# Block products of the query projection: their sums and splits moved to GpSimd, the products reordered, scores waiting per head, key columns turned

## The diff under test

The sums of weight and row blocks and both parts of their split are made by GpSimd alone: each sum is computed twice, once into the raw tile and once into the rounded tile, and GpSimd subtracts them. Before, ScalarE made the rounded copy, and the low part came from VectorE (weights) or GpSimd (rows). The sixth and seventh product change places and banks: `s4*b22` goes into bank 3 once the second running sum is made, `a22*-t4` into bank 0 comes last. VectorE makes the two running sums before it normalises head 1, and the four quarters end in another order (head 0 is complete before head 1). TensorE's wait for all quarters is taken apart: the first value block no longer waits for them, the context of head 0 waits for the fifth step of the sums, and the second value block waits for the last quarters. Scores of a head wait for the queries of that head only; the wait for the bank of head 1's queries stands ahead of the keys. ScalarE writes the key columns in turned order (`j s` in place of `s j`), and the transpose of the probabilities reads its rows in order instead of with a stride of four.

```diff
@@ -1563,49 +1562,60 @@
                 ins.then_inc(bo_added, 1)
 
             def weight_sums(C):
-                i, n = C.wq, C.ws * 4
+                i, n = C.wq, C.ws * 10
+                a11, a12 = sq[:, 0:2, 0:P], sq[:, 2:4, 0:P]
+                a21, a22 = sq[:, 0:2, P:2 * P], sq[:, 2:4, P:2 * P]
                 gp.wait_ge(wq_in, 16 * (i + 1))
-                gp.tensor_tensor(ws_raw[:, 0], sq[:, 0:2, P:2 * P], sq[:, 2:4, P:2 * P], ALU.add).then_inc(ws_sum, 1)
-                gp.wait_ge(ws_sum, n + 1)
-                gp.tensor_tensor(ws_raw[:, 1], ws_raw[:, 0], sq[:, 0:2, 0:P], ALU.subtract).then_inc(ws_sum, 1)
-                gp.wait_ge(ws_sum, n + 2)
-                gp.tensor_tensor(ws_raw[:, 2], sq[:, 2:4, 0:P], ws_raw[:, 1], ALU.subtract).then_inc(ws_sum, 1)
-
-            def weight_sum_in_place():
-                gp.tensor_tensor(wq_raw[:, 0:2, P:2 * P], sq[:, 0:2, 0:P], sq[:, 0:2, P:2 * P], ALU.subtract).then_inc(ws_sum, 1)
+                gp.tensor_tensor(ws_raw[:, 0], a21, a22, ALU.add).then_inc(ws_step, 1)
+                gp.tensor_tensor(ws[0][:, 0], a21, a22, ALU.add).then_inc(ws_step, 1)
+                gp.wait_ge(ws_step, n + 1)
+                gp.tensor_tensor(ws_raw[:, 1], ws_raw[:, 0], a11, ALU.subtract).then_inc(ws_step, 1)
+                gp.tensor_tensor(ws[0][:, 1], ws_raw[:, 0], a11, ALU.subtract).then_inc(ws_step, 1)
+                gp.wait_ge(ws_step, n + 3)
+                gp.tensor_tensor(ws_raw[:, 2], a12, ws_raw[:, 1], ALU.subtract).then_inc(ws_step, 1)
+                gp.tensor_tensor(ws[0][:, 2], a12, ws_raw[:, 1], ALU.subtract).then_inc(ws_step, 1)
+                gp.wait_ge(ws_step, n + 6)
+                gp.tensor_tensor(ws[1][:], ws_raw[:], ws[0][:], ALU.subtract).then_inc(ws_step, 1)
+
+            def weight_sum_in_place(C):
+                a11, a21 = sq[:, 0:2, 0:P], sq[:, 0:2, P:2 * P]
+                hi, lo, raw = [t[:, 0:2, P:2 * P] for t in (wq[0], wq[1], wq_raw)]
+                gp.tensor_tensor(raw, a11, a21, ALU.subtract).then_inc(ws_step, 1)
+                gp.tensor_tensor(hi, a11, a21, ALU.subtract).then_inc(ws_step, 1)
+                gp.wait_ge(ws_step, C.ws * 10 + 9)
+                gp.tensor_tensor(lo, raw, hi, ALU.subtract).then_inc(ws_step, 1)
 
             def row_sums(C):
-                n, h, quad = (C.stage * 2 + C.quad) * 4, C.h, C.quad
+                n, h, quad = (C.stage * 2 + C.quad) * 11, C.h, C.quad
                 gp.wait_ge(lh_dve, C.ln * 2 + 2)
                 gp.wait_ge(lh_act, C.ln * 2 + 2)
                 if C.stage == 0:
                     gp.wait_ge(c_split, 2)
                 if C.stage == 2:
                     gp.wait_ge(out_done, 32)
+                b11, b12 = lt[:, 0:2, 0:HALF], lt[:, 0:2, HALF:QT]
+                b21, b22 = lt[:, 2:4, 0:HALF], lt[:, 2:4, HALF:QT]
                 one, two = t12_raw[h][:, quad, 0], t12_raw[h][:, quad, 1]
-                gp.tensor_tensor(one, lt[:, 0:2, HALF:QT], lt[:, 0:2, 0:HALF], ALU.subtract).then_inc(t_sum, 1)
-                gp.wait_ge(t_sum, n + 1)
-                gp.tensor_tensor(two, lt[:, 2:4, HALF:QT], one, ALU.subtract).then_inc(t_sum, 1)
-                gp.wait_ge(t_sum, n + 2)
-                gp.tensor_tensor(t4_raw[:, quad], lt[:, 2:4, 0:HALF], two, ALU.subtract).then_inc(t_sum, 1)
-
-            def row_sum_in_place(C):
-                at = C.quad * QT + HALF
-                gp.tensor_tensor(h_raw[:, 0:2, at:at + HALF], lt[:, 2:4, HALF:QT], lt[:, 0:2, HALF:QT], ALU.subtract).then_inc(t_sum, 1)
+                gp.tensor_tensor(one, b12, b11, ALU.subtract).then_inc(t_step, 1)
+                gp.tensor_tensor(t12[h][0][:, quad, 0], b12, b11, ALU.subtract).then_inc(t_step, 1)
+                gp.wait_ge(t_step, n + 1)
+                gp.tensor_tensor(two, b22, one, ALU.subtract).then_inc(t_step, 1)
+                gp.tensor_tensor(t12[h][0][:, quad, 1], b22, one, ALU.subtract).then_inc(t_step, 1)
+                gp.wait_ge(t_step, n + 3)
+                gp.tensor_tensor(t4_raw[:, quad], b21, two, ALU.subtract).then_inc(t_step, 1)
+                gp.tensor_tensor(t4[0][:, quad], b21, two, ALU.subtract).then_inc(t_step, 1)
 
             def rows_lo(C):
-                n, h, quad = (C.stage * 2 + C.quad) * 3, C.h, C.quad
-                gp.wait_ge(t_sum, (C.stage * 2 + C.quad) * 4 + 3)
-                gp.wait_ge(t_hi, n + 1)
-                gp.tensor_tensor(t12[h][1][:, quad], t12_raw[h][:, quad], t12[h][0][:, quad], ALU.subtract).then_inc(t_split, 1)
-                gp.wait_ge(t_hi, n + 2)
-                gp.tensor_tensor(t4[1][:, quad], t4_raw[:, quad], t4[0][:, quad], ALU.subtract).then_inc(t_split, 1)
-
-            def row_lo_in_place(C):
-                at = C.quad * QT + HALF
-                gp.wait_ge(t_hi, (C.stage * 2 + C.quad) * 3 + 3)
-                gp.tensor_tensor(h2[1][:, 0:2, at:at + HALF], h_raw[:, 0:2, at:at + HALF], h2[0][:, 0:2, at:at + HALF],
-                                 ALU.subtract).then_inc(t_split, 1)
+                n, h, quad, at = (C.stage * 2 + C.quad) * 11, C.h, C.quad, C.quad * QT + HALF
+                hi, lo, raw = [t[:, 0:2, at:at + HALF] for t in (h2[0], h2[1], h_raw)]
+                b12, b22 = lt[:, 0:2, HALF:QT], lt[:, 2:4, HALF:QT]
+                gp.tensor_tensor(raw, b22, b12, ALU.subtract).then_inc(t_step, 1)
+                gp.tensor_tensor(hi, b22, b12, ALU.subtract).then_inc(t_step, 1)
+                gp.wait_ge(t_step, n + 6)
+                gp.tensor_tensor(t12[h][1][:, quad], t12_raw[h][:, quad], t12[h][0][:, quad], ALU.subtract).then_inc(t_step, 1)
+                gp.tensor_tensor(t4[1][:, quad], t4_raw[:, quad], t4[0][:, quad], ALU.subtract).then_inc(t_step, 1)
+                gp.wait_ge(t_step, n + 8)
+                gp.tensor_tensor(lo, raw, hi, ALU.subtract).then_inc(t_step, 1)
 
             def used(C):
                 gp.wait_ge(q_full, C.plain + 2)
@@ -1617,24 +1627,19 @@
                 add_bo(h, st, 0)
                 row_sums(unit(0, 0))
                 used(unit(0, 0))
-                row_sum_in_place(unit(0, 0))
                 rows_lo(unit(0, 0))
-                row_lo_in_place(unit(0, 0))
                 add_bo(h, st, 1)
-                if biases:
-                    value_bias(biases[0])
+                value_bias(biases[0])
                 weight_sums(unit(1, 0))
+                used(unit(0, 1))
+                weight_sum_in_place(unit(1, 0))
                 row_sums(unit(0, 1))
                 rows_lo(unit(0, 1))
-                used(unit(0, 1))
-                weight_sum_in_place()
-                row_sum_in_place(unit(0, 1))
-                row_lo_in_place(unit(0, 1))
                 for g in range(1, G):
                     if g < G - 1:
                         gp.wait_ge(fast_full, 7 * unit(g, 1).fast + 7)
                         weight_sums(unit(g + 1, 0))
-                        weight_sum_in_place()
+                        weight_sum_in_place(unit(g + 1, 0))
                     if g < len(biases):
                         value_bias(biases[g])
 
@@ -1658,26 +1663,6 @@
                 act.wait_ge(wq_in, (i + 1) * 16)
                 act.activation(wq[0][:, 2:4, P:2 * P], sq[:, 2:4, P:2 * P], ACT.Copy).then_inc(wq_hi, 1)
 
-            def weight_sums_hi(C):
-                act.wait_ge(ws_sum, C.ws * 4 + 3)
-                act.activation(ws[0][:], ws_raw[:], ACT.Copy).then_inc(ws_hi, 1)
-
...
@@ -1694,7 +1679,7 @@
             def key_out(C, hd):
                 act.wait_ge(k_full, C.n * 2 + (hd + 1))
                 wait_apart(act)
-                act.activation(kT[hd][:, :, 0:L], ps[:, BANK_K, :].rearrange("p (b t) -> p b t", b=4), ACT.Identity,
+                act.activation(kT[hd][:, :, 0:L].rearrange("p b (j s) -> p b s j", s=TB), ps[:, BANK_K, :].rearrange("p (b s j) -> p b s j", b=4, j=4), ACT.Identity,
                                bias=head_col(C, "bk", hd)).then_inc(k_out, 1)
 
             def exps(A, hd):
@@ -1749,27 +1734,20 @@
                 query_out(C, 1, BANK_K)
 
             def second(A, C):
-                N = Unit(C.h, C.st, 1, 0)
                 exps(A, 0)
                 key_out(C, 0)
                 split_one(wo, so, wo_in, wo_hi, C.wq)
                 exps(A, 1)
                 key_out(C, 1)
                 roots(C.ln)
-                rows_hi(A)
-                row_in_place_hi(A)
                 split_one(wk, sk, wk_in, wk_hi, C.wkv + 1)
                 context_hi(A, 0)
                 context_hi(A, 1)
                 norm_hi(C.ln, C.st, 1)
-                weight_sums_hi(N)
-                rows_hi(C)
                 query_out(C, 0, BANK_Q)
                 split_q(C.wq + 1, 0)
                 query_out(C, 1, BANK_K)
                 split_q_fast(C.wq + 1)
-                weight_sum_in_place_hi(N)
-                row_in_place_hi(C)
 
             def slot(A, C):
                 exps(A, 0)
@@ -1879,42 +1853,33 @@
                 v.wait_ge(wq_hi, i * 2 + 2)
```

(76 more changed lines are left out.)

## The program it belongs to

```python
def _cross_attention(q_in, kv_in, wq, bq, wk, bk, wv, bv, wo, bo, bias_k, bias_v):
    qh = (q_in @ wq + bq).reshape(b, q_len, H, K)      # 16 sequences of 128 rows, D = 512, H = 16, K = 128
    kh = (kv_in @ wk + bk).reshape(b, t, H, K)
    vh = (kv_in @ wv + bv).reshape(b, t, H, K)
    kh = jnp.concatenate([kh, jnp.broadcast_to(bias_k, (b, 1, H, K))], axis=1)
    vh = jnp.concatenate([vh, jnp.broadcast_to(bias_v, (b, 1, H, K))], axis=1)
    logits = jnp.einsum('bqhk,bthk->bhqt', qh, kh) / scale
    weights = jax.nn.softmax(logits, axis=-1)
    ctx = jnp.einsum('bhqt,bthk->bqhk', weights, vh).reshape(b, q_len, H * K)
    return ctx @ wo + bo

x = res + _cross_attention(layer_norm(x), xf_1, ...)   # and once more with xf_2 and other weights
```

## Baseline

| | before |
|---|---|
| time, median of 3 runs | 3046.22 us (3045.54 to 3048.42) |
| the profiled execution: its own time | 3053.35 us |
| its span | 3051.5 us |
| mean granted TensorE clock | 0.972 |
| PE busy | 2832.4 us, 93% |
| DVE busy | 2132.2 us, 70% |
| ACT busy | 1079.8 us, 35% |
| POOL busy | 745.4 us, 24% |

### Profiler output for the unedited kernel

The page is one execution under the profiler, slowest core; times in us unless marked ns, Lnnn a source line. Parts: engine busy times, 40 slices in busy tenths (PEclk is TensorE's granted clock), DMA queues, the critical chain, the costliest instruction groups (busy, mean ns, idle before and its releaser), DMA issues.

```text
span 3051.5 us, 44176 instructions
## 1 busy us (share of the span) xinstructions
PE 2832.4 (93%) x15360; PEld 2145.7 (70%) x15360; DVE 2132.2 (70%) x3247; ACT 1079.8 (35%) x2429; POOL 745.4 (24%) x541
## 2 busy tenths in 40 slices
PE   5989898997988999998999999989999989999899
PEld 2333333334767888887888878778888878888687
DVE  6989989897766666667666674566666676666644
ACT  3232323232434333334333343343333343333332
POOL 2847667572014101014010010041010140100100
PEclk8989898997999999999999999999999999999999
DMA  4010010111241222222222221122222222222111
GB/s 160 1 29 28 19 38 2 55 42 42 83 156 63 79 95 80 79 80 80 83 89 72 96 91 62 55 101 80 95 80 80 80 80 83 88 73 84 47 55 55
DMA packets 140963, 216.69 MB, mean 71 GB/s; under 512 B 10112, under 2 KB 76672, under 8 KB 139744
## 3 DMA queue, kind: packets, MB, share of 16 engines
q1 hardware_dynamic: 137984, 211.49, 19.9%
q0 software_dynamic: 2880, 3.94, 0.6%
HBM read 165.32 MB, written 46.14 MB: 69 GB/s over the span
## 4 chain that ended last, share of the span: by engine, by line
PE 50%; DVE 10%; issue 4%; POOL 3%; ACT 2%; DMA 1%; DVEq 1%; ACTq 0%; POOLq 0%; SPq 0%
PE ca_ps L60 15%; PE ca_ps L62 14%; PE ca_ps L61 14%; PE ca_ps L2227 4%; PE ca_ps L2237 3%; DVE xres L1902 3%; DVE ca_pr L1947 2%; DVE ca_wv_lo L1921 1%; DVE ca_stats L68 1%; POOL ca_t_lo L1600 1%; ACT ca_pr L1704 1%; DVE ca_pb L1951 1%; DVE ca_x L1908 1%; DVE ca_mx L1939 0%; DMA xres<-pb_dram 0%
## 5 line engine op out<-in xcount | busy, mean ns | idle before, releaser
L1704 ACT ACTIVATE ca_pr<-ca_ps,ca_nb 128x129 f32<-128x129 f32 x512 | 181.8, 368 | 475.0 <-DVE ca_nb L1941 474.5
L60 PE MATMUL ca_ps<-ca_wv_hi,ca_ctx_hi 128*128 128x256 f32 x1024 | 301.5, 294 | 27.2 <-DVE xres L1902 25.2
L617 DVE TENSOR_TENSOR_SCAN tm_xn<-tm_wd,tm_vb 128x512 f32<-128x512 f32 x256 | 298.5, 1208 | 13.4 <-POOL tm_xf L322 0.8
L62 PE MATMUL ca_ps<-ca_wv_hi,ca_ctx_lo 128*128 128x256 f32 x1024 | 286.2, 279 | 0.0
L61 PE MATMUL ca_ps<-ca_wv_lo,ca_ctx_hi 128*128 128x256 f32 x1024 | 286.0, 279 | 0.0
L60 PE MATMUL ca_ps<-ca_wo_hi,ca_ct_hi 128*128 128x512 f32 x640 | 255.1, 399 | 4.9 <-DVE ca_ct_lo L1955 4.1
L61 PE MATMUL ca_ps<-ca_wo_lo,ca_ct_hi 128*128 128x512 f32 x640 | 253.4, 396 | 0.0
L62 PE MATMUL ca_ps<-ca_wo_hi,ca_ct_lo 128*128 128x512 f32 x640 | 253.1, 395 | 0.0
L1568 POOL TENSOR_TENSOR ca_ws_raw<-ca_sq 128x256 f32<-128x256 f32 x28 | 22.9, 818 | 931.1 <-PE ca_ps L62 931.1
L60 PE MATMUL ca_ps<-ca_h_hi,ca_wq_hi 128*128 128x512 f32 (+1 forms) x656 | 226.4, 345 | 4.7 <-DVE ca_h_lo L1987 4.4
L60 PEld LDWEIGHTS ca_ps<-ca_wv_hi,ca_ctx_hi 128*128 128x128 f32 x1024 | 192.8, 188 | 52.5 <-DVE xres L1902 49.4
(11 more groups left out here) (277 smaller groups left out, 7026.9 us busy)
## 6 DMA issues: line engine op xcount, KB each, us to landing
pb_dram<-ca_pb SPq DMA_DIRECT2D x128, 256.0 KB, 2.0
xres<-pb_dram SPq DMA_DIRECT2D x128, 256.0 KB, 2.7
ca_sq<-in_wq SPq DMA_DIRECT2D x49, 512.0 KB, 5.8
ca_so<-in_wo SPq DMA_DIRECT2D x48, 512.0 KB, 3.6
ca_sk<-in_wk SPq DMA_DIRECT2D x33, 512.0 KB, 7.0
ca_sv<-in_wv SPq DMA_DIRECT2D x32, 512.0 KB, 3.7
x_dram<-xres SPq DMA_DIRECT2D x8, 1024.0 KB, 4.2
ca_bvr<-in_bvb SPq DMA_DIRECT2D x32, 256.0 KB, 5.3
```

The costliest lines, as they stand in the source:

```text
L60: pe.matmul(out, lhs[0], rhs[0], start=first, stop=False)
L62: return pe.matmul(out, lhs[1], rhs[0], start=False, stop=last)
L617: v.tensor_tensor_scan(state[t % 2][:, d, :], wd[:, g].rearrange("p b t -> p (b t)"), pair[:, d, :], 0.0, ALU.mult, ALU.add).then_inc(scan ...
L1704: ins = act.activation(pr[:, b, :], ps[:, BANK_SC + b // 2, o:o + KW], ACT.Exp, bias=nbs[hd][:, b:b + 1], scale=SCALE, accum_out=sms[hd][: ...
```

## On the chip

Run time went down by 1.6%.

| | before | after |
|---|---|---|
| time, median (lowest to highest, 4 runs each) | 3045.88 us (3039.29 to 3048.42) | 2994.55 us (2989.95 to 3001.81) |
| span of the profiled execution | 3051.5 us | 2988.2 us |
| mean granted TensorE clock | 0.972 | 0.975 |

The ratio of after to before is 0.9837, with a 95% interval of 0.9811 to 0.9863: the change makes the kernel about 50 us faster.

A forecast was written before the change was run, and what follows sets the result against it. The prediction took TensorE to bound the kernel in the slots, nearly without a gap except the stop for the last query quarter. Its sum was 3046 - 39 - 6 = 3001 us, between 2982 and 3022.

The forecast's parts named there:

- 39 us from the slots: After head 1's keys in 56 slots, TensorE's stop for the last query quarter vanishes: 56 x 0.7 = 39 us.
- 6 us from the stage starts: At stage starts, the scores' wait per head and removed ScalarE copies hung on GpSimd's row sums give back perhaps 6 us.
- The size of the stop: Between last key and first value matmul, about 0.7 us lost per slot, more than the 25.2 us idle total counted.
- a faster transpose lies off the path: VectorE's transpose of the probabilities: making it faster was said to lie off the path, with no gain counted.
- GpSimd and VectorE do hold each other up: Strongest way to a slower kernel, in GpSimd's weight chains: 72 us cost, about 3073 us; chance of slower 0.04.
- 12 us likely: GpSimd's weight chain in the slots: likelier length 12 us, or 20 us even at the slow operation times.
- slower case: GpSimd's weight chain takes 24 us or more, and TensorE waits 3 us in each of 24 chains inside the stages.
- 21 us of room: From a weight chain's begin to the next slot's products, about 21 us are left; the chain should just fit.

## Looking back

### Why the prediction was right, and where its reasons were not

The prediction was 3001 us in a range of 2982 to 3022, made of 39 us from the slots and 6 us from the stage starts. The kernel took 2994.55 us against 3045.88 us before. The main cause is the one that it named: TensorE no longer stops for the last query quarter ahead of the value products. With that wait taken apart in the kernel before, and only the order of products and sums that goes with it, the kernel took 3001.41 us (ratio 0.9862), which is most of the change's 0.9837, and one slot went from 26.08 to 25.37 us; in the changed kernel it is 25.35 us. The order alone would not have done it: in that kernel the last quarter starts 0.63 us behind the last key matmul, where it was 0.37 us before, so with the wait in its old place TensorE would have stopped.

**The size of the stop.** The prediction put it at 0.7 us, more than the 0.45 us of idle time that the profile counts, by the distance of the starts of the two matmuls around it (0.93 us where 0.23 us is usual). The slots lost 0.73 us. The distance between starts was the right measure.

**That a faster transpose lies off the path was wrong.** VectorE's transpose went from 1.11 to 0.71 us. It stands ahead of the quarters in VectorE's order, and the quarters were what TensorE stopped for. With the turned key columns alone the kernel took 3029.14 us (ratio 0.9954), and a slot 25.83 us. In the changed kernel the two remedies overlap: with the old wait put back it took 3015.75 us and a slot 25.77 us, so the sooner quarters had by themselves closed about 0.3 us of the 0.73 us stop. The step fails, but the sum stands, since the moved wait closes the stop with the transpose of 1.11 us as well (slots of 25.37 us).

**The stage starts were mis-sized, twice, and the misses partly cancel.** Predicted was a gain of 6 us from the scores' wait per head together with the ScalarE copies that hung on GpSimd. The four stage starts gained 24.7 us, and the four slots behind them lost 10.2 us, 14.5 us net. That the time fell within the range is in part luck: with the loss in those slots taken away, as told below, the kernel took 2968.94 us, which is below the range. Most of the gain is that of ScalarE's order. Before, ScalarE stood waiting for GpSimd's row sums and came to the query copy, for which TensorE waited, only after them (timeline of ScalarE, before):

```profile
1396.07 1.06 ACT L1672 ACTIVATE ca_t_hi<-ca_t_raw 128x1024 fp32r<-128x1024 f32 x1 [2.41 <-POOL ca_t_raw L1588]
1397.42 0.63 ACT L1674 ACTIVATE ca_t_hi<-ca_t_raw 128x512 fp32r<-128x512 f32 x1 [0.29 <-POOL ca_t_raw L1590]
1397.95 0.67 ACT L1692 ACTIVATE xres<-ca_ps,ca_hv 128x512 f32<-128x512 f32 x1
```

TensorE's waits in this stage start, before (1365.5 to 1403.8 us):

```profile
PE ca_ps L2227 <- ACT xres L1692: 3.8, 1, 3.8
```

Those 3.8 us were followed by a lower clock, a cost which the prediction left out. The stretch by engine (start and end, length, then busy us with the number of instructions for TensorE, its weight loads, VectorE, ScalarE and GpSimd, then granted clock, DMA share and GB/s), before:

```profile
1365.50:1403.80 38.30, 31.25 (x174) 26.50 (x174) 30.45 (x44) 20.05 (x43) 26.48 (x18) 0.96 0.15 49
```

After:

```profile
1345.40:1377.00 31.60, 29.29 (x171) 24.88 (x172) 25.30 (x43) 17.41 (x36) 23.18 (x20) 1.00 0.18 59
```

The granted clock is 0.96 before and 1.00, the full 2.4 GHz, after; with the same work TensorE's busy time falls by 2.0 us. The lower clock lies right behind the stop of 3.8 us, before (columns as above; 0.51 and 0.50 is the level of 1.2 GHz):

```profile
1390.00:1395.00 5.00, 5.00 (x24) 4.09 (x23) 3.33 (x5) 0.85 (x1) 4.76 (x5) 1.00 0.00 2
1395.00:1400.00 5.00, 1.28 (x6) 0.72 (x4) 0.83 (x1) 3.64 (x6) 4.84 (x4) 1.00 0.00 0
1400.00:1402.00 2.00, 1.93 (x9) 1.96 (x10) 1.76 (x2) 0.02 (x1) 2.00 (x2) 0.51 0.00 0
1402.00:1403.00 1.00, 1.00 (x4) 0.81 (x4) 0.16 (x1) 0.42 (x1) 1.00 (x2) 0.50 0.00 0
```

There the eight score matmuls took 2.06 us, where they take 1.05 in a slot. So of the 6.7 us that this stage start gained, about 2 are clock and the rest is idle time. With GpSimd's part alone in the kernel before, stage starts went from 154.1 to 139.0 us, 15.1 of the 24.7 us. With scores that wait for both heads again the changed kernel's stage starts take 135.0 us in place of 129.4, so 5.6 us are the wait per head; the other 4 us were not taken apart. The wait per head is worth nothing in the end: without it the changed kernel took 2990.63 us, as what it gains in stage starts and turns it gives back in the slot behind.

**GpSimd and VectorE do hold each other up, but in another place.** The prediction feared this for the weight chains in the slots, at 12 us likely and 24 us in its slower case, against 21 us of room. They take 10.9 us, and in the changed kernel the slots with a chain are as long as those without (25.36 and 25.35 us). The loss is in the first slot behind a stage start, where GpSimd now makes the row sums of the second quad, 17 us at a stretch. Timeline of VectorE there, after:

```profile
1388.57 0.41 DVE L1873 TENSOR_TENSOR ca_x<-ca_x,ca_ps 128x256 f32<-128x256 f32 x1
1388.90 3.15 DVE L1886 TENSOR_TENSOR ca_wv_lo<-ca_sv,ca_wv_hi 128x1024 fp32r<-128x1024 f32 x1
```

Timeline of GpSimd in the same stretch, after:

```profile
1388.60 2.38 POOL L1615 TENSOR_TENSOR ca_t_lo<-ca_t_raw,ca_t_hi 128x1024 fp32r<-128x1024 f32 x1
1390.93 2.27 POOL L1616 TENSOR_TENSOR ca_t_lo<-ca_t_raw,ca_t_hi 128x512 fp32r<-128x512 f32 x1
1393.16 1.30 POOL L1618 TENSOR_TENSOR ca_h_lo<-ca_h_raw,ca_h_hi 128x512 fp32r<-128x512 f32 x1
```

VectorE's subtraction takes 1.21 us in other slots. Here it starts 0.30 us after GpSimd's, and ends 1.07 us after GpSimd's has ended; GpSimd's next one, which takes 1.3 us alone, starts in between and takes 2.27, about 1 us too long. They run one after the other (to within 0.14 us), not side by side. VectorE's addition at 1388.57, which has one operand in PSUM, keeps its 0.41 us beside the same GpSimd work. The Trainium skill, "SBUF — State Buffer", section "SBUF: two separate sides", says that a VectorE instruction with two inputs in SBUF and a GpSimd instruction that reads SBUF lock each other out of a shared port: whichever starts first holds it for the whole instruction. These rows agree. The port is not always handed over after one instruction: with GpSimd's part alone in the kernel before, a VectorE product that takes 0.69 us elsewhere took 5.98 us in such a slot, and ended 0.56 us after the last of three GpSimd operations in a row.

TensorE waits 2.5 us for that subtraction, and the overlap costs it more than this one wait. VectorE comes late to the subtraction, as its earlier operations were slowed too (timeline of VectorE, after, in the same slot):

```profile
1377.69 1.26 DVE L1906 TENSOR_SCALAR ca_nb<-ca_mx 128x4 f32<-128x4 f32 x1
...
1380.73 1.23 DVE L1912 TENSOR_TENSOR ca_pr<-ca_pr,ca_rs 128x512 f32<-128x512 f32 x1
```

Without GpSimd's work beside them they take 0.17 and 0.69 us. ScalarE's exponentials wait for the first of the two, and TensorE's next scores wait 1.4 us for those. The granted clock is 0.94 in three of the four slots. With GpSimd's row sums held back until the first slot's products were done, the subtraction starts 9.0 us after the slot's first maximum in place of 11.9 and TensorE does not stop for it, the wait for the exponentials falls to 0.3 us, and the clock is 1.00 in all four slots. The four first slots went from 121.8 to 101.7 us and the kernel to 2968.94 us (ratio 0.9745): by the slots this overlap costs the change 20 us (25.6 us by the medians), more than the +10.2 us by which those slots stand above before, since the moved wait ought to have made them shorter too.

The 3.1 us of the turns and the 2.4 us of the MLP stretch were not taken apart beyond this: with scores waiting for both heads the turns take 2.4 us more.

### What to carry to other kernels

Price a stop of TensorE by the distance between the starts of the matmuls around it, and then put work that doesn't need the awaited result into the gap; here that, with the order of products and sums it needs, gave 43 us where the whole change gave 51. Everything that stands ahead of the awaited result in the producer's order is on the path too, even when it belongs to another chain, as the transpose did. When work is moved to GpSimd, look for the stretch where VectorE has operations on SBUF alone that TensorE awaits, directly or through ScalarE: the time of the GpSimd chain alone, 10.9 us against 21 us of room, said nothing of the 20 us lost elsewhere.

### What was not expected of the hardware

- The strides of 32-bit elements cost time on both sides of the turned columns. VectorE's transpose of 128x512 took 1.11 us when it read with a stride of four elements and 0.71 us when it read in order; ScalarE's copy of 128x512 from PSUM took 0.69 us when it wrote in order and 1.21 us when it wrote with a stride of 32. The second was free here, as ScalarE had room.
- A VectorE subtraction of 128x1024 with both operands in SBUF took 3.15 us in place of 1.21 beside a GpSimd operation of 2.38 us that began 0.30 us sooner. A product of 128x512 took 5.98 us in place of 0.69 beside three GpSimd operations in a row. A scaling of 128x4, with one operand in SBUF and a constant, took 1.26 us in place of 0.17; the transpose of 128x512, from SBUF to SBUF, kept its 0.71 us in the same slots.
